# Slot mixture on TensorE: another order of a step's groups, and a mix in 32-column blocks

### What does this kernel compute?

```python
def _L2_ffn_ref(x, phi, W, b):
    logits = jnp.einsum('bmd,dnp->bmnp', x, phi)
    dispatch = jax.nn.softmax(logits, axis=0)
    bsz, m, n, p = logits.shape
    combine = jax.nn.softmax(logits.reshape(bsz, m, n * p), axis=-1).reshape(bsz, m, n, p)
    slots = jnp.einsum('bmd,bmnp->bnpd', x, dispatch)
    y = jnp.einsum('bnpd,nde->bnpe', slots, W) + b[None, :, None, :]
    out = jnp.einsum('bnpd,bmnp->bmd', y, combine)
    return out
...
x = x + _L2_ffn_ref(_layernorm(x, axis=-1), L2_ffn_phi, L2_ffn_W, L2_ffn_b)
```

### Which lines change?

In a step the slots now come first and both expert halves stand together behind them, followed by the mix as before; the swap of the tall row (`swap_tall`) comes ahead of both. A mix is done in four blocks of 32 columns for each product, in place of two blocks of 64, so it has 16 matmuls in place of 8.

```diff
@@ -1857,10 +1857,10 @@
                     pe.wait_ge(added, u)
                 for tt in range(2):
                     for c in range(2):
-                        for h in range(2):
-                            last = nc.tensor.matmul(mix_ps[64 * h:64 * h + 64, tt, :],
-                                                    combT[:, c, 2 * g + tt, 64 * h:64 * h + 64], outs[u % 3][:, c, h, tt, :],
-                                                    start=(c == 0), stop=(c == 1))
+                        for j in range(4):
+                            last = nc.tensor.matmul(mix_ps[32 * j:32 * j + 32, tt, :],
+                                                    combT[:, c, 2 * g + tt, 32 * j:32 * j + 32], outs[u % 3][:, c, j // 2, tt, :],
+                                                    start=(c == 0), stop=(c == 1), tile_position=(0, 32 * j))
                 last.then_inc(mix_done, 1)
@@ -1896,10 +1896,10 @@
                 fill_slots(i, 0)
                 turn(i, 7)
                 for g in range(1, 8):
-                    experts(i, g - 1, 0)
                     if g == (1 if i else 2) and ahead:
                         swap_tall(i + 1)
                     fill_slots(i, g)
+                    experts(i, g - 1, 0)
                     experts(i, g - 1, 1)
                     if g >= 2:
                         mix(i, g - 2)
```

### Where does the old version spend its time?

How to read it: one execution, slowest core, us unless ns; L and a number is a source line. 1 busy time by engine, 2 the same in 40 slices (tenths; PEclk the granted TensorE clock), 3 DMA queues, 4 the chain that set the end, 5 groups by cost and what they waited for, 6 DMA issues and landing times. The chain is left out here.

```text
span 1031.8 us, 26604 instructions
## 1 busy us (share of the span) xinstructions
PE 857.6 (83%) x10453; PEld 625.7 (61%) x10453; DVE 749.6 (73%) x1825; ACT 572.7 (56%) x1316; POOL 437.1 (42%) x286
## 2 busy tenths in 40 slices
PE   4274798889739996889878999999999999878888
PEld 3152554778526775545556777777777776644567
DVE  4989787678765544688797758576776758589974
ACT  4172244567615553467687484756648484246774
POOL 5000220597226776198205343342516253509820
PEclk9587899899959999899979999999999999899999
DMA  5411000400051112200010000000000000000001
GB/s 161 123 50 82 1 1 1 171 2 2 17 223 46 52 52 63 59 1 2 3 50 2 27 3 27 3 27 3 27 15 14 28 2 3 2 2 1 2 2 41
DMA packets 27127, 35.95 MB, mean 35 GB/s; under 512 B 7835, under 2 KB 20444, under 8 KB 26238
## 3 DMA queue, kind: packets, MB, share of 16 engines
q1 hardware_dynamic: 21310, 27.84, 8.4%
q0 software_dynamic: 2496, 5.12, 1.8%
q10 hardware_dynamic: 3200, 1.31, 0.5%
HBM read 26.98 MB, written 7.27 MB: 33 GB/s over the span
## 5 line engine op out<-in xcount | busy, mean ns | idle before, releaser
L2129 DVE TENSOR_TENSOR soft_outs<-soft_expert_ps,soft_bias 128x512 f32<-128x512 f32 x128 | 87.3, 688 | 89.5 <-PE soft_expert_ps L1847 89.5
L1847 PE MATMUL soft_expert_ps<-soft_W,soft_slots 128*32 128x128 f32 x4096 | 138.4, 278 | 9.7 <-issue 4.5
L1847 PEld LDWEIGHTS soft_expert_ps<-soft_W,soft_slots 128*32 128x32 f32 x4096 | 106.0, 110 | 40.7 <-issue 37.3
L1939 ACT ACTIVATE soft_slots<-soft_slot_ps 128x512 f32<-128x512 f32 x128 | 69.5, 594 | 85.2 <-PE soft_slot_ps L1833 83.5
L953 POOL TENSOR_TENSOR l_prob<-l_prob,l_inv 128x1024 f32<-128x1024 f32 x48 | 91.3, 1901 | 40.4 <-DVE l_inv L1107 39.0
L2024 POOL TENSOR_TENSOR l_ring<-l_ring,soft_inv 128x1024 f32<-128x1024 f32 x15 | 35.1, 2373 | 106.2 <-DVE soft_inv L2122 57.7
L1092 DVE TENSOR_REDUCE l_under<-l_score 128x16 f32<-128x1024 f32 x48 | 58.8, 1224 | 26.7 <-PE l_score L1173 14.4
L1794 PE MATMUL soft_slot_ps<-phi,xnT 128*128 128x256 f32 x256 | 69.3, 408 | 7.4 <-ACT soft_spread L1927 4.7
L1861 PE MATMUL soft_mix_ps<-soft_outs,soft_combT 128*64 128x128 f32 x1024 | 70.1, 279 | 1.5 <-DVE soft_acc L2145 1.5
L982 PE MATMUL l_turned<-ident,l_prob 128*128 128x128 f32 x384 | 52.4, 279 | 21.9 <-POOL l_prob L953 21.9
L1056 ACT ACTIVATE l_probT<-l_turned 128x512 f32<-128x512 f32 x96 | 52.1, 594 | 33.2 <-PE l_turned L982 33.2
(11 more groups left out here) (450 smaller groups left out, 2174.4 us busy)
## 6 DMA issues: line engine op xcount, KB each, us to landing
moe_w<-in_moe_W SPq DMA_DIRECT2D x2, 2048.0 KB, 10.1
soft_W<-in_soft_W SPq DMA_DIRECT2D x16, 256.0 KB, 2.8
kept<-early SPq DMA_DIRECT2D x1, 2048.0 KB, 6.3
l_keys<-in_moe_b SPq DMA_DIRECT2D x1, 2048.0 KB, 8.2
l_asked<-kept SPq DMA_DIRECT2D x1, 2048.0 KB, 13.0
ctxT<-in_ctxT SPq DMA_DIRECT2D x1, 1024.0 KB, 5.1
moe_rows<-xn_tok SPq DMA_DIRECT2D x4, 256.0 KB, 3.7
expert_rings<-moe_back SPq DMA_DIRECT2D x4, 256.0 KB, 6.1
```

What stands on the lines that cost most here:

```text
L1847: last = nc.tensor.matmul(expert_ps[c][32 * j:32 * j + 32, h, tt, :], slots[u % 3][:, h, tt, 128 * c + 32 * j:128 * c + 32 * j + 32], W[i ...
L1939: last = nc.scalar.activation(slots[u % 3][:, h], slot_ps[h][:], ACT.Copy)
L2129: nc.vector.tensor_tensor(outs[u % 3][:, c].rearrange("p h t d -> p (h t) d"), expert_ps[c][:].rearrange("p h t d -> p (h t) d"), bias[i % ...
```

### What were the times without the change?

| | |
|---|---|
| time, median of 3 | 1032.79 us (1032.47 to 1032.89) |
| span of the profiled execution | 1031.8 us |
| TensorE matmul busy | 857.6 us (83%) |
| TensorE weight load busy | 625.7 us (61%) |
| VectorE busy | 749.6 us (73%) |
| ScalarE busy | 572.7 us (56%) |
| GpSimd busy | 437.1 us (42%) |
| expert matmuls (L1847), 4096 records | 138.4 us busy, 278 ns mean |
| mix matmuls (L1861), 1024 records | 70.1 us busy, 279 ns mean |

### What was expected?

TensorE was taken to bound the kernel inside the slot mixture, its groups following without a gap. The terms -15.7 (shape changes), -1.2 (swap) and +2 (first pass) sum to -15 us: 1018 us, range 1012 to 1025.

### Did it help?

Run time went down by 1.5%.

The changed kernel takes 1018.4 us (median of four, 1016.93 to 1018.76), the kernel before 1032.84 us beside it: ratio 0.9851, 95% interval 0.9839 to 0.9863. The prediction was 1018 us, range 1012 to 1025. The profiled execution took 1018.33 us, its span is 1016.5 us; 15.3 us less than the span of before.

A forecast was written before the change was run, and what follows sets the result against it.

The forecast's parts named there:

- Two shape changes fewer per step: Slot mixture: 0.28 us less in six steps and the final halves and mix of each of eight passes, 15.7 us.
- The swap of the tall row fills a wait: Pass starts: swap can fill TensorE's 0.64 us wait for first slots in six passes; 1.2 us credited, ScalarE copying late.
- The first pass pays 2 us: First pass: a half now comes behind the swap, VectorE gets its first half a microsecond later; 2 us charged.
- All of it lies on TensorE's path: Slot mixture: the whole 15.7 us from fewer block shape changes was taken to be on TensorE's path.
- The last pass: Counted among the eight passes: 0.28 us less in each of six steps and in the final two halves and mix.
- The strongest case named for a slower kernel: Shape change isn't the 0.14 us cost; doubled matmuls lengthen the mix 0.1 us in 64 places: about 1041 us; slower 0.04.

### Why was the prediction right?

The forecast was 1018 us and the time is 1018.4. The main cause of the gain is as predicted: TensorE loses 0.14 to 0.15 us whenever the next group of matmuls has blocks of another shape, and the change removes two of four such changes in every step. A step went from 4.11 to 3.82 us. Kernels with the same arithmetic and four, three and two changes per step have steps of 4.11, 3.97 and 3.82 us, and four changes put back into each mix of the changed kernel made it 33 us slower, 1051.7 us.

Point by point:

- *Two shape changes fewer per step, 56 x 0.28 = 15.7 us.* Right in mechanism and size. In a whole pass the stretch from its first mix to the next swap of the part sums is 1.76 us shorter (22.72 us against 24.48), and twelve changes fewer stand in it, 0.147 us each. A thirteenth lies just ahead of the first mix. The forecast counted fourteen a pass at 0.14, one too many (the first step of the six follows a half, so no change led into it), at a price a little low: 1.96 us against 1.91.
- *Both parts of the change are needed for this.* The forecast didn't say so outright, but it counted the two together. The runs say otherwise: with the narrow mix alone, in the old order, the step is 3.82 us as well and the kernel takes 1019.8 us. The new order alone leaves the wide mix between two other shapes, a step of 3.97 us, and takes 1027.2 us. The narrow mix is the change that counts.
- *The swap of the tall row fills a wait, credited 1.2 us in all, 0.2 a pass.* The waits of a pass's start went from 0.64 + 0.17 to 0.25 + 0.50 us, which is 0.06 us and not 0.2: ScalarE's late copy took back nearly all. But the start of a pass, from its first slots to its first mix, is 0.65 us shorter (8.75 us against 9.40). About 0.15 of it is the thirteenth change just named; the other 0.5 comes with the swap, which now stands behind transposes of its own block shape and no longer between a half and the slots, so that two more changes of shape are gone. So this term was too small, by about 0.3 us a pass. A run bears it out: with the narrow mix in the old order, moving nothing but the swap ahead of the first half took a pass from 45.24 to 44.74 us.
- *The first pass pays 2 us.* Right for the profiled execution: the wait for VectorE there went from 1.28 to 3.26 us, and the pass as a whole is only 0.1 us shorter. With the narrow mix in the old order it is 1.3 us shorter (34.96 us against 36.29), so the new order costs 1.2 us there. The forecast left out the clock: in another execution of the same code TensorE went on at half clock behind this wait of 3.26 us, and the first pass took 39.07 us in place of 36.17.
- *All of it lies on TensorE's path.* Wrong by 0.3 us in each later pass. At the end of a pass VectorE works without a gap, and TensorE, which gets there earlier, needs 13.23 us in place of 12.93 from the swap of the part sums to the next first slots. With VectorE's sums done one step earlier that stretch is 12.51 us, and the changed kernel takes 1015.1 us in place of 1018.4.

The errors on the swap and on VectorE cancel: per pass -1.91 - 0.50 + 0.30 = -2.11 us, and the forecast had -1.96 - 0.2 = -2.16. That the total came within half a microsecond is partly this luck.

- *The last pass* was counted like the others and is 3.5 us shorter. About 1 us is a wait for VectorE that went from 3.32 to 2.36 us. Another part is the granted clock. Stretches of both kernels behind this wait (first the group with the wait; then, in the windows, stretch, length, busy time and count of TensorE, weight load, VectorE, ScalarE and GpSimd, granted clock, DMA share, GB/s), first the kernel before:

```profile
880.33 1.94 PE L1847 MATMUL soft_expert_ps<-soft_W,soft_slots 128*32 128x128 f32 x32 [3.32 <-DVE soft_outs L2129]
...
880.00:885.00 5.00, 4.67 (x56) 3.45 (x60) 1.47 (x3) 0.68 (x2) 4.80 (x6) 0.50 0.00 0
885.00:890.00 5.00, 5.00 (x108) 3.82 (x104) 1.99 (x4) 1.06 (x3) 5.00 (x3) 0.88 0.02 3
```

and the changed kernel:

```profile
870.00:875.00 5.00, 5.00 (x97) 4.24 (x90) 1.99 (x4) 0.36 (x1) 4.86 (x5) 0.66 0.02 3
```

Before, TensorE is at work again from 880.33, and 4.67 x 0.50 + 5 x 0.12 = 2.9 us of full-speed work are lost from there to the lower level (1.2 GHz); after, 5 x 0.34 = 1.7 us. So about 1.2 us of the 15.3 us between the two profiled spans is clock in this pass. It was not in the forecast. Against these gains stand the waits of the first and the last mix of the pass for the accumulation, 0.3 us longer each (0.77 to 1.07 and 0.73 to 1.03). In all the last pass beat its share of the forecast by 1.5 us, and the mixture began 1.5 us later in the second profile, in code that the change doesn't touch: this too cancels by luck.

The strongest case named for a slower kernel, that the narrow mix gains nothing and its doubled matmuls cost 0.1 us each time, is refuted: a narrow mix takes 0.87 us between groups of its own shape and 0.99 ahead of the slots, the wide one 1.02 between groups of other shapes.

### What carries over to other kernels?

Count how often consecutive groups of matmuls change their block shape, and try giving neighbours the same shape even if that takes twice the matmuls: here each change costs 0.14 to 0.15 us of a saturated TensorE, and a mix of 16 narrow matmuls is no slower than one of 8 wide ones. The price shows in any trace where two groups of one shape happen to stand together: compare the distance of starts there with that between groups of different shapes. When TensorE gets faster, look at the stretch where another engine has no idle time in its timeline; here moving VectorE's sums one step earlier brought 3 us more (1018.4 to 1015.1 us). The fastest kernels kept the old order, with the narrow mix, the swap ahead of the first half and the early sums: 1011.0 us, and 1005.7 us with the slots of two pairs made together. Beware of a change that lengthens a wait of TensorE, as the new order did in the first pass: the clock behind it can cost more than the wait (2.9 us beside 2.0).

### What did the runs show of the hardware?

- A VectorE operation on 16 columns takes 0.17 us alone and 2.29 us beside GpSimd operations of 2.33 us; a copy of 16 columns took 2.92 us beside a memset. VectorE operations that read PSUM and SBUF kept their 0.69 us beside the same GpSimd work. Moving the small ones under GpSimd's next operations made the kernel 6 us slower; moving them to where GpSimd is idle made all of them 0.17 to 0.25 us long.
- After TensorE had waited 3.32 us for VectorE, its granted clock was at 0.50, that is 1.2 GHz, for the whole of the stretch from 880 to 885 us of the kernel before. The length of the wait alone doesn't set this. In the first pass of the kernels with the new order TensorE waits 3.26 us, and it went on at the lower level in five of seven profiled executions and at the full one in two, with the same code in front of the wait; the lower level cost 2.9 us. After waits of at most 1.28 us at the same place it went on at full clock in all seven. In one kernel it did so after 3.41 us in the last pass. What decides was left open.
- The stage behind the mixture, the same code in all kernels, took from 111.8 us at a mean granted clock of 1.00 to 115.4 us at 0.94.
